# Fused attention and feed-forward block: constants on separate semaphores, turned rows copied by two engines, chunk 1 turned at every second product, last chunk's rotated key first

### What is the reference?

```python
# x: [4, 4096, 2048]; 16 heads, 128 + 64 (rotary) wide for q and k, 128 for v
xn  = layernorm(x)
q_c  = rms_norm(xn @ wq_down.T,  q_norm_w)    # 2048 -> 1536
kv_c = rms_norm(xn @ wkv_down.T, kv_norm_w)   # 2048 -> 512
k_rope = rope(xn @ wk_rope.T)                 # 2048 -> 64, shared by the heads
q = concat(q_c @ wq_up.T, rope(q_c @ wq_rope.T))
k, v = kv_c @ wkv_up.T                        # k is joined with k_rope
s = softmax(causal(q @ k.T / sqrt(192))) @ v @ wo.T
g = silu((silu(xn @ gate.T * gs) * (xn @ up.T * us)) @ down.T * ds)
out = x + s * g
```

### What does the change do?

- The identity for turning (`i16`) has a semaphore of its own; TensorE waits for it alone, VectorE no longer waits for any constant at its start, and the other four constants are waited for where they are first used. They are also issued in another order.
- Of the four banks of a turned tile, VectorE copies the first and third, ScalarE the second and fourth, with a semaphore each (`freed`, `freed_act`); the waits for a free bank go by the bank's own former user.
- Chunk 0: the second half of a tile's normalization stands ahead of the former tile's turning. Chunk 1: its tiles are turned behind products 0, 2, 4 of chunk 0's keys and values and behind the second `q`, and no longer behind products 0, 1, 2, 3.
- In a foreign chunk the query scales of the chunk before (`qc`) stand behind its fourth product and no longer behind its second.
- The bank of a `kv` product is waited for alone, and no longer all four.
- In the last chunk `kr` is made first; the second stage's TensorE waits for the last squares as well.

```diff
-                ev = [A(0, 0), B(0, 0), A(0, 1), T(0, 0), B(0, 1), A(0, 2), T(0, 1), B(0, 2), A(0, 3), T(0, 2), B(0, 3),
+                ev = [A(0, 0), B(0, 0), A(0, 1), B(0, 1), T(0, 0), A(0, 2), B(0, 2), T(0, 1), A(0, 3), B(0, 3), T(0, 2),
                       T(0, 3), A(1, 0), B(1, 0), A(1, 1), B(1, 1)]
-                ev += weave(kv(0), {0: [T(1, 0), A(1, 2), B(1, 2)], 1: [T(1, 1), A(1, 3), B(1, 3)], 2: [T(1, 2)],
-                                    3: [T(1, 3)]})
-                ev += weave(q(0, 0, 1, 2), {0: [("xs", 0)]})
+                ev += weave(kv(0), {0: [T(1, 0)], 1: [A(1, 2), B(1, 2)], 2: [T(1, 1)], 3: [A(1, 3), B(1, 3)], 4: [T(1, 2)]})
+                ev += weave(q(0, 0, 1, 2), {0: [("xs", 0)], 1: [T(1, 3)]})
...
-                    return weave(kv(n), {0: [T(m, 0), B(m, 2)], 1: [T(m, 1), B(m, 3), ("qc", n - 1)], 2: [T(m, 2)],
-                                         3: [T(m, 3)], 4: [("xs", m)] if own else []})
+                    return weave(kv(n), {0: [T(m, 0), B(m, 2)], 1: [T(m, 1), B(m, 3)], 2: [T(m, 2)],
+                                         3: [T(m, 3), ("qc", n - 1)], 4: [("xs", m)] if own else []})
...
-                ev += foreign(2, 3, True) + own(3) + foreign(4, 5, True) + own(5) + foreign(6, 7, False) + kv(7)
+                ev += foreign(2, 3, True) + own(3) + foreign(4, 5, True) + own(5) + foreign(6, 7, False)
+                last = kv(7)
+                ev += [last[4]] + last[:4] + last[5:]
...
+            by_act = lambda key: key[1] == "t" and key[2] % 2 == 1
+            FREED = {**rank([k for k in RING if not by_act(k)]), **rank([k for k in RING if by_act(k)])}
+            def slot_free(g, k):
+                if k < 0:
+                    return
+                if by_act(RING[k]):
+                    g.wait_ge(freed_act, FREED[RING[k]])
+                else:
+                    g.wait_ge(freed, FREED[RING[k]])
...
             def a_sync(e):
-                for out_, in_ in ((i16, i16_d), (i32, i32_d), (mask, mask_d), (qnw, qnw_d), (kvnw, kvnw_d)):
+                e.dma_start(out=i16[:], in_=i16_d).then_inc(unit_in, 16)
+                for out_, in_ in ((mask, mask_d), (qnw, qnw_d), (kvnw, kvnw_d), (i32, i32_d)):
                     e.dma_start(out=out_[:], in_=in_).then_inc(consts_in, 16)
...
             def a_tensor(e):
-                g.wait_ge(consts_in, 80)
+                g.wait_ge(unit_in, 16)
...
-                            g.wait_ge(freed, k - 2)
+                            slot_free(g, k - 3)
...
-                            g.wait_ge(kv_set, 4 * (KVJ[n] - 1))
+                            g.wait_ge(kv_set, 4 * (KVJ[n] - 2) + job[1] + 1)
                         else:
-                            g.wait_ge(freed, SLOT[(n,) + job] - 2)
+                            slot_free(g, SLOT[(n,) + job] - 3)
...
             def a_vec(e):
-                g.wait_ge(consts_in, 80)
...
-                        for j in range(4):
+                        for j in (0, 2):
                             k = SLOT[n, "t", 4 * t + j]
...
                         if job[0] == "q":
+                            g.wait_ge(consts_in, 64)
...
                     elif ev_[0] == "ka":
+                        g.wait_ge(consts_in, 64)
...
             def a_scalar(e):
+                    elif ev_[0] == "T":
+                        _, n, t = ev_
+                        place_free(g, n)
+                        for j in (1, 3):
+                            k = SLOT[n, "t", 4 * t + j]
+                            g.wait_ge(t_mm, TMM[n, "t", 4 * t + j])
+                            e.activation(r3(xt[n % 2][:], NDC)[:, 4 * j:4 * j + 4, t * 128:(t + 1) * 128],
+                                         r3(ps_mm[k % 3][:], 4), AF.Copy).then_inc(freed_act, 1)
...
             def r_tensor(e):
-                g.wait_ge(freed, len(RING))
+                g.wait_ge(freed, N_FREED)
+                g.wait_ge(freed_act, N_FREED_ACT)
+                g.wait_ge(sq_done, len(SQ))
```

More of the change, by code:

```diff
@@ L238, in build @@
             ps_st = ps("ps_st", [128, 512], F32)
-            consts_in, kvw_in, qw_in = sem("a_consts_in"), sem("a_kvw_in"), sems("a_qw_in", 4)
+            unit_in, consts_in, kvw_in, qw_in = sem("a_unit_in"), sem("a_consts_in"), sem("a_kvw_in"), sems("a_qw_in", 4)
             x_in, xt_in, cs_in = sems("a_x_in", 5), sems("a_xt_in", 4), sems("a_cs_in", 2)
@@ L244, in build @@
             xn_done, sq_done, add_done = sem("a_xn_done"), sem("a_sq_done"), sem("a_add_done")
-            ones_set, ln_set, freed, t_mm = sem("a_ones_set"), sem("a_ln_set"), sem("a_freed"), sem("a_t_mm")
+            ones_set, ln_set, t_mm = sem("a_ones_set"), sem("a_ln_set"), sem("a_t_mm")
+            freed, freed_act = sem("a_freed"), sem("a_freed_act")
             kro_set, kv_set = sem("a_kro_set"), sem("a_kv_set")
@@ L305, in build @@
             TMM = rank([k for k in RING if k[1] == "t"])
+            by_act = lambda key: key[1] == "t" and key[2] % 2 == 1
+            FREED = {**rank([k for k in RING if not by_act(k)]), **rank([k for k in RING if by_act(k)])}
+            N_FREED, N_FREED_ACT = len([k for k in RING if not by_act(k)]), len([k for k in RING if by_act(k)])
+            def slot_free(g, k):
[5 more added lines that the diff above has]
+                    g.wait_ge(freed, FREED[RING[k]])
             XSLOT = {tt: tt if tt < 5 else tt - 3 if tt < 8 else tt % 2 for tt in range(32)}
@@ L341, in chunk_ready @@
                 if n in TURNED:
-                    g.wait_ge(freed, SLOT[n, "t", 15] + 1)
+                    g.wait_ge(freed, FREED[n, "t", 14])
+                    g.wait_ge(freed_act, FREED[n, "t", 15])
                 else:
@@ L369, in a_sync @@
                 for t in range(4):
-                    e.wait_ge(xt_in[t], 16 * 3)
+                    g.wait_ge(xt_in[t], 16 * (8 - len(TURNED)))
                 e.nop().then_inc(stage_done, 1)
@@ L520, in a_vec @@
                             e.tensor_tensor(rt[1][:], bk[64:128, :], w_[64:128, :], ALU.mult).then_inc(freed, 1)
-                            e.wait_ge(freed, SLOT[(n,) + job] + 1)
+                            e.wait_ge(freed, FREED[(n,) + job])
                             e.tensor_tensor(kro[0:64, c * 512:(c + 1) * 512], rt[0][:], rt[1][:],
@@ L828, in r_vec @@
                 for t in range(4):
-                    g.wait_ge(xt_in[t], 16 * 3)
+                    g.wait_ge(xt_in[t], 16 * (8 - len(TURNED)))
                 for h, k in HALVES:
```

### What did one profiled run look like?

How to read it: one execution, slowest core, us unless ns; L and a number is a source line. 1 busy time by engine, 2 the same in 40 slices (tenths; PEclk the granted TensorE clock), 3 DMA queues, 4 the chain that set the end, 5 groups by cost and what they waited for, 6 DMA issues and landing times.

```text
span 3843.3 us, 62657 instructions; the slowest of 8 cores (3808.4 to 3843.3 us)
## 1 busy us (share of the span) xinstructions
PE 3646.5 (95%) x22384; PEld 1895.4 (49%) x22384; DVE 1780.4 (46%) x3298; ACT 1127.1 (29%) x1504; POOL 882.3 (23%) x1460
## 2 busy tenths in 40 slices
PE   3988799999999999999999999999999799999999
PEld 1443344566455555555555555555554344444444
DVE  5455432233566666666666666666665011111111
ACT  2232200122344444444444444444443000000000
POOL 1222221100233333333333333233332100010000
PEclk9999899999999999999999999999999999999999
DMA  9444553487688989889888989899898855696664
GB/s 210 123 138 122 119 136 75 129 222 209 124 138 135 149 137 140 140 135 145 134 141 135 151 138 135 135 146 146 138 148 126 220 115 115 160 234 121 121 121 88
DMA packets 814606, 547.04 MB, mean 142 GB/s; under 512 B 662240, under 2 KB 721888, under 8 KB 806496
## 3 DMA queue, kind: packets, MB, share of 16 engines
q0 software_dynamic: 113440, 245.44, 35.5%
q1 hardware_dynamic: 683728, 233.59, 33.3%
q10 hardware_dynamic: 17136, 64.02, 5.7%
HBM read 409.69 MB, written 107.48 MB: 135 GB/s over the span
## 4 chain that ended last, share of the span: by engine, by line
PE 85%; DMA 5%; DVE 4%; ACT 3%; issue 2%; SPq 1%; ACTq 0%; DVEq 0%; POOL 0%; POOLq 0%
PE ps_g L1136 15%; PE ps_u L1136 15%; PE bk L1303 15%; PE ps_s L1101 6%; PE ps_o L1121 6%; PE bk L1315 6%; PE ps_s L1104 6%; PE ps_p L803 4%; PE ps_p L816 3%; PE ps_p L809 3%; PE ps_mm L449 3%; PE ps_r L786 2%; PE ps_kv L449 2%; DMA pt<-pp 2%; DVE st L486 1%
## 5 line engine op out<-in xcount | busy, mean ns | idle before, releaser
L1213 ACT ACTIVATE pp<-ps_s,bia,scq 128x1024 bf16<-128x1024 f32 (+3 forms) x640 | 687.9, 1076 | 979.5 <-DVE bia L1165 561.4
L1159 DVE TENSOR_REDUCE nmx<-ps_s 128x1 f32<-128x1024 f32 (+3 forms) x640 | 678.4, 1060 | 503.2 <-PE ps_s L1104 292.9
L1136 PE MATMUL ps_g<-qx,gu 128*128 128x512 bf16 x2112 | 480.7, 381 | 7.3 <-DVE tg L1188 5.6
L1136 PE MATMUL ps_u<-qx,gu 128*128 128x512 bf16 x2112 | 480.3, 381 | 0.0
L1036 POOL TENSOR_SCALAR ost<-oacc,linv 128x128 bf16<-128x128 f32 x256 | 154.7, 604 | 953.4 <-DVE linv L1182 951.2
L1101 PE MATMUL ps_s<-hd 128*128 128x512 bf16 (+3 forms) x1280 | 339.7, 347 | 33.3 <-ACT pp L1213 33.2
L1121 PE MATMUL ps_o<-hd,pt 128*128 128x129 bf16 x4352 | 355.9, 220 | 4.7 <-DMA pt<-pp 3.3
L1303 PE MATMUL bk<-dw,qx 128*128 128x512 bf16 x1536 | 334.6, 380 | 14.7 <-DMA dw<-downP 14.7
L1104 PE MATMUL ps_s<-kro,hd 128*128 128x512 bf16 (+3 forms) x1280 | 340.5, 348 | 0.0
L1121 PEld LDWEIGHTS ps_o<-hd,pt 128*128 128x128 bf16 x4352 | 292.0, 98 | 95.4 <-issue 5.9
L1329 DVE TENSOR_TENSOR yt<-bk,ds_s 128x512 f32<-128x512 f32 x64 | 39.0, 681 | 602.6 <-PE bk L1303 602.6
(11 more groups left out here) (129 smaller groups left out, 4201.4 us busy)
## 6 DMA issues: line engine op xcount, KB each, us to landing
dw<-downP POOLq DMA_DIRECT2D x88, 512.0 KB, 5.2
xb<-xk ACTq DMA_DIRECT2D x26, 1024.0 KB, 5.8
hscr<-hst POOLq DMA_DIRECT2D x88, 256.0 KB, 2.5
gu<-gateP POOLq DMA_DIRECT2D x168, 128.0 KB, 4.8
gu<-upP POOLq DMA_DIRECT2D x168, 128.0 KB, 5.1
vscr<-stv SPq DMA_DIRECT2D x64, 264.0 KB, 4.2
kscr<-w SPq DMA_DIRECT2D x64, 256.0 KB, 4.3
xo<-xk ACTq DMA_DIRECT2D x64, 256.0 KB, 4.4
```

The lines of the kernel that those rows point to most:

```text
L1136: mm = e.matmul(bk[:], W[:, dc * 128:(dc + 1) * 128], xc[hf][:, dc * 512:(dc + 1) * 512], start=(dc == 0), stop=(dc == NDC - 1))
L1159: e.tensor_reduce(nmx[n % 8][:], r3(ps_s[n % 2][:], 2)[:, :, 0:w], AX.XY, ALU.max, negate=True)._wait_ge(sc_done, n + 1).then_inc(max_set, 1)
L1213: e.activation(r3(pp[n % NP][:, 0:2 * w], 2), r3(ps_s[n % 2][:], 2)[:, :, 0:w], AF.Exp, bias=bia[n % 8][:], scale=scq[:, i:i + 1])._wait_g ...
```

### How long did it take before?

| what | value |
|---|---|
| time, median of 3 runs (range) | 3843.68 us (3839.26 to 3964.2) |
| the profiled execution's own time | 3844.85 us |
| span of its slowest core (core 6) | 3843.3 us |
| spans of the 8 cores | 3808.4 to 3843.3 us |
| TensorE busy | 3646.5 us (95% of the span) |
| VectorE, ScalarE, GpSimd busy | 1780.4, 1127.1, 882.3 us |
| TensorE in 0 to 36.4 us, and in 36.4 to 82 us | 0 and 20.75 us busy |
| TensorE in 82 to 162 us, and in 162 to 520 us | 77.7 of 80 and 300.4 of 358 us busy |
| DMA in 0 to 36.4 us | 225 GB/s |

### What was predicted before the run?

The prediction took TensorE to bound the first stage wherever its data are there, though at the start it has none. Gains of 23 + 6 + 6 = 35 us gave 3809 us, with a range of 3793 to 3830 us.

### Faster or slower?

Run time went down by 0.75%.

The changed kernel takes 3813.4 us (median) against 3843.8 us: 30.4 us less, a ratio of 0.9925 with a 95% interval of 0.991 to 0.9941. That is within the predicted 3793 to 3830 us. The profiled execution took 3813.1 us; its slowest core is now core 1 (span 3811.6 us), where it was core 6 before. The medians take in a few slow runs, in which the cores of a die ran at a lower granted clock (one of the four of the changed kernel, 4464.2 us); the ratios go by the other runs alone.

The account below looks back on a forecast made before the run.

Parts of the forecast that it names:

- Gain up to the first product: Start of the kernel: first key product at 42 us instead of 65.0, waiting for its weights `wkr`; 23 us gained.
- Chunk 0's products with chunk 1's turnings: Chunk 0 from 65.0 to 95.6 us, five products and four turnings: of 8.5 us idle, 6 us come back.
- the turnings are spaced out and copied by two engines: Reason given for getting back 6 of the 8.5 us idle between 65.0 and 95.6 us.
- Foreign chunks: TensorE's waits for VectorE's copies of turned rows: of 14 us left outside chunk 0's stretch, 6 us gained.
- The last chunk: Last chunk's new order: saving on the rotated key may be given back waiting for the last squares; 0 us.
- The strongest way to a slower kernel: Late weights cancel the early start and ScalarE's 40 new copies delay its squares on TensorE's path: 28 us more, 3872 us.
- The margin that the forecast counted on: Query weights at the start: first quarter there at about 55 us, before its use near 66 us.
- The sum of 35 us: Whole kernel: 23 + 6 + 6 us gained, with 0 for the last chunk; later stages simply start earlier.

### Why was the prediction right, and where it was not?

**The main cause is as forecast: the constants.** VectorE and TensorE had waited for five small constants on one semaphore, the last of which let the first statistics start at 31 to 36 us on the eight cores; with the identity on a semaphore of its own they start at 7 to 9 us, when the first row tile lands. The kernel before with this edit alone took 3820.6 us against 3845.6 us in the same runs (ratio 0.9929, interval 0.9907 to 0.9951) and starts its second stage's first up-projection 23.2 us earlier; the whole change took 0.9925 (0.991 to 0.9941) and starts it 29.6 us earlier. The parts overlap: with all else changed and the constants back on one semaphore the kernel took 3829.4 us and reaches that mark 13.5 us later than the changed one. Later stages only shift: from that mark to the end it is 3362.6 us before and 3361.8 us after.

**Gain up to the first product: forecast 23 us, measured 22.2** (medians of the cores, 63.1 to 40.9 us). The step that made it right was to ask what the first product waits for next. It is the weights of the rotated key: on the slowest core they landed 38.4 us after their issue at 3.8 us, and TensorE waited 1.3 to 3.3 us for them on seven of the eight cores. But the forecast had chunk 0 turned at about 32 us, 10 us ahead of the weights, from a median landing of 15.7 us for a row tile. On the slowest core the row tiles landed one after another, the fourth of chunk 0 at 30.1 us, and its last turned bank was copied out at 40.1 us, only 2 us ahead of the weights; that the error cost nothing was luck. The new order of chunk 0 and the two-engine copies add next to nothing here: with them and the constants put back on one semaphore, the way from the first statistics to the first product is 25.2 us against 28.8 us before, but once the constants are split, the first product starts at 40.9 us with these edits and at 41.1 us without.

**Chunk 0's products with chunk 1's turnings: forecast 6 us gained, measured 2.2 lost** (first product to the rotated key of chunk 1: 54.6 us before, 56.8 after). The forecast counted from the first product to the first query product, where it is 30.6 us before and 28.6 after (medians of the cores); but one of the four turnings has moved behind that mark. The failed step was "the turnings are spaced out and copied by two engines", read as less waiting. With chunk 1 turned behind the first four products again, and all else as changed, the stretch takes 52.3 us. The `kv` products have banks of their own; the rotated key and the queries share the ring of three with the turned tiles, so a tile turned behind them waits 1.25 us for VectorE to take the product out, ahead of the tile's own copies. The new placing put two of four tiles there. The other half of the step, the copies by two engines, seems to hold with the old placing: with the constants split and nothing else changed the stretch is 54.3 us, and there the four tiles wait 5.7 us for copies, against 3.4 us with the two engines.

**Foreign chunks: forecast 6 us, measured 5.6** (rotated key of chunk 1 to that of chunk 6: 322.7 to 317.1 us). The size was right, in good part by luck. The forecast took the 6 us from TensorE's waits for copies of turned rows, and these fell by 2.3 us only (15.5 to 13.2 us in this stretch, medians of the cores). It also counted 14 us of such waits there, with some 7 of the 21.1 us inside chunk 0's stretch; the trace has 5.5 inside it. With VectorE making all copies again the stretch takes 316.1 us, and with the query scales back in their old place 316.5 us, and the waits for copies stay at 13.2 and 13.4 us; with neither edit (the constants split and nothing else changed) they are 15.4 us. So either of the two is enough for these 2.3 us. What brings the other 3.3 us stays open.

**The last chunk: forecast 0, measured 3.9 us gained** (rotated key of chunk 6 to the second stage: 33.8 to 29.9 us). The forecast set a saving on the rotated key against the wait for the last squares, which came to 2.4 us, and left out what stood ahead of the last chunk: TensorE waited 7.88 us there for VectorE to empty the four `kv` banks. Waiting for one bank shortened it to 5.90 us, and the rotated key, which needs no `kv` bank, filled 3.4 us more. With the rotated key last again the stretch is 31.7 us.

The strongest way to a slower kernel (weights so late that the start gives nothing, and ScalarE's copies all delaying its squares) didn't come about. The weights of the rotated key landed 36.8 us after their issue in the median of the cores, against 36.4 before. For the queries the forecast had the first quarter of the weights at about 55 us; on the changed kernel's slowest core it landed at about 68 us (63.8 us after its issue), ahead of its use at 71.9 us, and with chunk 1 turned in the old places TensorE waited for it on two cores, by 0.40 us at most. The margin that the forecast counted on was gone, almost without a cost. ScalarE's copies delayed nothing that these runs can tell: the first up-projection starts at 451.6 us with them and at 449.4 us without.

The sum of 35 us was 5 us too large. The errors of 8 us in one term and 4 us in another partly cancelled, and the time of 3809 us is 4 us from the measured one.

### What carries over to other kernels?

Wait for each constant where it is first used, and let the engine that is first to work wait for its own data alone; then look for the next landing that ends the wait, since faster work ahead of it is worth nothing. Put fillers such as transposes behind work that doesn't use their ring of banks. A product that needs no busy bank belongs into the gap where the others wait for theirs, and a gain in a sum should be tested by undoing parts: here the two-engine copies gave nothing with chunk 1's tiles in their new places, and the new placing cost 3 to 4.5 us.

### What did the runs show that was not expected?

Small transfers took long while large ones were under way. Five constants of 2 to 64 KB, issued one after the other by SyncE, landed some 6 to 7 us apart while row tiles and weights filled the DMA engines; the last, of 2 KB, took 32.5 us. DMA issues of the kernel before in 0 to 45 us (slowest core; count, KB each, median us to landing):

```profile
i<-ident SPq DMA_DIRECT2D x1, 64.0 KB, 14.2
mask_s<-mask SPq DMA_DIRECT2D x1, 64.0 KB, 20.9
i<-ident SPq DMA_DIRECT2D x1, 32.0 KB, 7.8
qnw_s<-qnw SPq DMA_DIRECT2D x1, 6.0 KB, 26.7
kvnw_s<-kvnw SPq DMA_DIRECT2D x1, 2.0 KB, 32.5
```

The order counted more than the size: in the changed kernel the fourth in the queue, the same 2 KB, took 23.3 us, and the 64 KB identity, now fifth and last, 28.8 us. The Trainium skill, on the page "DMA: Bandwidth & Descriptors", section "Queues, rings and completion order", says that each DMA engine takes turns between the queues it has work for, a packet at a time; landings at even steps whatever the size don't contradict that, but no run here took the large transfers away, so the cause is not shown.

A gap on TensorE cost more than its length. Windows of the kernel before and of the changed one over the four `kv` products of the last chunk (us; busy us and count of PE, PEld, DVE, ACT, POOL; granted clock; DMA share; GB/s):

```profile
456.00:472.20 16.20, 16.13 (x66) 6.93 (x67) 0.00 (x0) 1.79 (x3) 3.10 (x3) 0.87 0.09 37
```

```profile
433.40:447.50 14.10, 13.97 (x64) 6.20 (x64) 3.85 (x6) 1.79 (x3) 3.10 (x3) 1.00 0.10 39
```

Behind 7.88 us of idling the granted clock was 0.87 over the stretch, so a part of it ran at 1.2 and not at 2.4 GHz, and the same 64 matmuls took 16.06 us; behind 2.46 us of idling it was 1.00 and they took 13.97 us. With the rotated key last again it was 5.90 us of idling, 0.90 and 15.48 us. The Trainium skill's page "TensorE: Matmul & The Clock Gate", Part 1, says that the clock falls to its lower level when the engine idles and rises again with work; these rows agree. The granted clock doesn't show all of it: the changed kernel's first 16 matmuls, at 42.53 us, took 5.68 us, where others took 3.62, at a granted clock of 1.00.
